# Conv3 with stationary weights in two 64-row halves, its sum with z taken transposed, in a fused convolution and token-layer kernel on 8 cores

## What was changed

Conv3's folded weights become the stationary operand: two matmuls with 64 rows each (rows 0 to 63 for one half of the tokens, 64 to 127 for the other) and 448 columns, into two banks, with the result channel by token. VectorE adds bias and the transposed z (`zt_sb`, still there from conv1) into `yc_sb`, TensorE transposes that back to tokens in seven transposes (`turn_back`), and VectorE takes the maximum with zero and adds x straight from PSUM. The eviction of conv2 becomes one operation over 128 partitions instead of two over 64. In VectorE's order `residual` 0 stands earlier, ahead of features 4; `z_sb` is free once it is transposed, while `zt_sb` is held until the sum is made.

```diff
-        w3_sb = sb("w3_sb", [P, NO, C])
+        w3_sb = sb("w3_sb", [P, C])
...
-        h2_sb = sb("h2_sb", [P, NJ, NO, NH // NJ])
+        h2_sb = sb("h2_sb", [P, NH])
+        yc_sb = sb("yc_sb", [P, NJ, P])
...
                 def conv3(g):
-                    v = g % RING
-                    pe.wait_ge(h2_ready, 2 * (g + 1))
+                    pe.wait_ge(h2_ready, g + 1)
                     if g == 0:
                         pe.wait_ge(setup_steps, CONV3_SETUP)
                     if g >= 1:
-                        pe.wait_ge(x1_steps, 2 * g - 1)
+                        pe.wait_ge(x1_ready, g)
+                    for o in range(NO):
+                        rows = slice(CM * o, CM * o + CM)
+                        last = nc.tensor.matmul(p3[:, 512 * o:512 * o + NH], w3_sb[rows], h2_sb[rows], start=True, stop=True)
+                    last.then_inc(c3_psum, 1)
+
+                def turn_back(g):
+
+
+                    pe.wait_ge(yc_ready, g + 1)
                     for j in range(NJ):
-                        for o in range(NO):
-                            last = nc.tensor.matmul(p3[CM * o:CM * o + CM, P * j:P * j + P], h2_sb[:, j, o], w3_sb[:, o],
-                                                    start=True, stop=True)
-                    last.then_inc(c3_psum, 1)
+                        last = nc.tensor.transpose(p3[:, P * j:P * j + P], yc_sb[:, j], ident)
+                    last.then_inc(x1_psum, 1)
...
                     if c > 0 and g >= GROUPS - LAST_FREE:
 
                         if c == 1:
-                            pe.wait_ge(x1_steps, 2 * GROUPS - 1)
+                            pe.wait_ge(x1_ready, GROUPS)
...
                     elif step < DRAINS:
                         at(step - 5, GROUPS, conv2, 0)
+                        at(step - 6, GROUPS, turn_back)
                         at(step - 8, GROUPS, features)
...
                     else:
                         at(step - 8, GROUPS, features)
                         at(step - 5, GROUPS, conv2, 0)
+                        at(step - 6, GROUPS, turn_back)
                         at(step - 10, GROUPS, outputs)
...
-                    for o in range(NO):
-                        rows = slice(CM * o, CM * o + CM)
-                        nc.scalar.activation(h2_sb[rows, :, o].rearrange("p j (a k) -> p j a k", k=NK),
-                                             p2[rows, 0:NH].rearrange("p (k j a) -> p j a k", k=NK, j=NJ), ACT.Relu,
-                                             scale=bn_scale[rows, BN_SCALE2:BN_SCALE2 + 1],
-                                             bias=bn_bias[rows, BN_SCALE2:BN_SCALE2 + 1]).then_inc(h2_ready, 1)
+                    nc.scalar.activation(h2_sb[:].rearrange("p (j a k) -> p j a k", j=NJ, k=NK),
+                                         p2[:, 0:NH].rearrange("p (k j a) -> p j a k", k=NK, j=NJ), ACT.Relu,
+                                         scale=bn_scale[:, BN_SCALE2:BN_SCALE2 + 1],
+                                         bias=bn_bias[:, BN_SCALE2:BN_SCALE2 + 1]).then_inc(h2_ready, 1)
...
                     if part == 0:
                         dve.wait_ge(c3_psum, g + 1)
-                        nc.vector.tensor_tensor(z, p3[:, 0:NT], z, ALU.add).then_inc(x1_steps, 1)
+                        for o in range(NO):
+                            last = nc.vector.scalar_tensor_tensor(yc_sb[:, :, 64 * o:64 * o + 64],
+                                                                  p3[:, 512 * o:512 * o + NH].rearrange("p (j a) -> p j a", j=NJ),
+                                                                  bn_bias[:, BN_SCALE3:BN_SCALE3 + 1], zt_sb[:, v, :, 64 * o:64 * o + 64],
+                                                                  ALU.add, ALU.add)
+                        last.then_inc(yc_ready, 1)
                     else:
-                        dve.wait_ge(x1_steps, 2 * g + 1)
+                        dve.wait_ge(x1_psum, g + 1)
                         if g >= RING:
                             dve.wait_ge(out_stored[v], 16 * pair)
-                        nc.vector.scalar_tensor_tensor(o_sb[:, v].rearrange("p j c -> p (j c)"), z, 0.0, x_sb[:, v].rearrange("p j c -> p (j c)"),
-                                                       ALU.max, ALU.add).then_inc(x1_steps, 1)
+                        nc.vector.scalar_tensor_tensor(o_sb[:, v].rearrange("p j c -> p (j c)"), p3[:, 0:NT], 0.0,
+                                                       x_sb[:, v].rearrange("p j c -> p (j c)"),
+                                                       ALU.max, ALU.add).then_inc(x1_ready, 1)
...
                         at(step - 12, GROUPS, post, 8)
+                        at(step - 6, 1, split_conv3)
+                        at(step - 7, GROUPS, residual, 0)
                         at(step - 9, GROUPS, features, 4)
                         at(step - 9, GROUPS, features, 5)
-                        at(step - 6, 1, split_conv3)
                         at(step - 9, GROUPS, features, 6)
                         at(step - 2, GROUPS, stats1, 2)
-                        at(step - 7, GROUPS, residual, 0)
                         at(step - 2, GROUPS, stats1, 3)
                         at(step - 7, GROUPS, residual, 1)
...
                     else:
                         at(step - 9, GROUPS, features, 3)
                         at(step - 3, GROUPS + BEHIND, inverse, 0)
+                        at(step - 7, GROUPS, residual, 0)
                         at(step - 9, GROUPS, features, 4)
                         at(step - 3, GROUPS + BEHIND, inverse, 1)
                         at(step - 9, GROUPS, features, 5)
...
                         at(step - 9, GROUPS, features, 6)
                         at(step - 3, GROUPS + BEHIND, inverse, 3)
                         at(step - 12, GROUPS, post, 5)
+                        at(step - 7, GROUPS, residual, 1)
                         at(step - 12, GROUPS, post, 6)
-                        at(step - 7, GROUPS, residual, 0)
                         at(step - 12, GROUPS, post, 7)
-                        at(step - 7, GROUPS, residual, 1)
                         at(step - 12, GROUPS, post, 8)
```

More of the change, by code:

```diff
@@ L136, in build @@
         bn_tmp = sb("bn_tmp", [P, 4])
-        diag = sb("diag", [P, 2 * C])
+        diag = sb("diag", [P, C])
         ones = sb("ones", [P, P])
-        w3_sb = sb("w3_sb", [P, NO, C])
+        w3_sb = sb("w3_sb", [P, C])
         l0_part = sb("l0_part", [FB, 3, 2 * 2 * U0], BF16)
@@ L227, in build @@
         c3_psum = sem("c3_psum")
-        x1_steps = sem("x1_steps")
+        yc_ready = sem("yc_ready")
+        x1_psum = sem("x1_psum")
+        x1_ready = sem("x1_ready")
         feat_steps = sem("feat_steps")
@@ L242, in build @@
         post_steps = sem("post_steps")
-        BN3_DIAG = 3
-        CONV3_SETUP = BN3_DIAG + 1 + 2 * NO
+        BN3_DIAG = 2
+        CONV3_SETUP = BN3_DIAG + 1
         N_SETUP = CONV3_SETUP + 9 + UNITS + 2
         N_BN = 5
-        N_CLEARED = 7
+        N_CLEARED = 6
         BN_SCALE1, BN_SCALE2, BN_SCALE3 = 0, 2, 3
@@ L278, in load @@
                     if g >= RING:
-                        sp.wait_ge(x1_steps, 2 * (g - RING + 1))
+                        sp.wait_ge(x1_ready, g - RING + 1)
                     sp.dma_start(x_sb[:, v].rearrange("p j c -> p (j c)"), x[g]).then_inc(x_loaded[v], 16)
@@ L334, in spread_conv3 @@
                     pe.wait_ge(setup_steps, BN3_DIAG)
-                    nc.tensor.matmul(p3[:, 0:2 * C], ones[:], diag[:], start=True, stop=True).then_inc(bn3_psum, 1)
+                    nc.tensor.matmul(p3[:, 0:C], ones[:], diag[:], start=True, stop=True).then_inc(bn3_psum, 1)
                 def transpose(g):
@@ L383, in conv2 @@
                         if g >= 1:
-                            pe.wait_ge(h2_ready, 2 * g)
+                            pe.wait_ge(h2_ready, g)
                     first = WSLOT * NK * v + WPAD + 2 * dx
@@ L419, in features @@
                     if g >= GROUPS - LAST_FREE:
-                        pe.wait_ge(h2_ready, 2 * GROUPS)
+                        pe.wait_ge(h2_ready, GROUPS)
                         pe.wait_ge(ft_ready, g)
@@ L553, in zt_out @@
                         act.wait_ge(c1_psum, g - RING + 1)
+                        act.wait_ge(yc_ready, g - RING + 1)
                     nc.scalar.copy(zt_sb[:, v].rearrange("p j t -> p (j t)"), pt[:, 0:NT]).then_inc(zt_ready, 1)
@@ L590, in normalise_act @@
                         if g >= RING:
-                            act.wait_ge(x1_steps, 2 * (g - RING + 1))
+                            act.wait_ge(zt_psum, g - RING + 1)
                     for j in range(1) if part == 0 else range(1, ACT_TILES):
@@ L702, in _ @@
                 nc.gpsimd.memset(feat[:], 0.0).then_inc(rings_cleared, 1)
-                nc.gpsimd.memset(h2_sb[:], 0.0).then_inc(rings_cleared, 1)
                 nc.gpsimd.memset(l0_sb[:], 0.0).then_inc(rings_cleared, 1)
@@ L750, in normalise @@
```

(21 more changed lines are left out.)

## The computation

```python
x = x + conv_block(ln_c(x))          # x: (32, 56, 56, 128) f32
t = tokens(x)
x = t + ffn(ln_t(t))

def conv_block(x):                   # here x is z, the normalised input
    h = relu(bn1(conv1x1(x, w1)))    # 128 -> 64 channels
    h = relu(bn2(conv3x3(h, w2)))    # 64 channels in 32 groups
    h = bn3(conv1x1(h, w3))          # 64 -> 128 channels: conv3
    return relu(h + x)               # z added before the relu
```

## Baseline

| | |
|---|---|
| median of 3 runs | 185.41 us (184.64 to 185.58) |
| the profiled execution's own time | 183.78 us |
| span of its slowest core | 182.0 us (cores 179.4 to 182.0) |
| TensorE busy | 159.3 us (88%) |
| VectorE busy | 144.7 us (80%) |
| ScalarE busy | 123.7 us (68%) |
| GpSimd busy | 83.6 us (46%) |
| share of the chain that ended last | PE 61%, ACT 14%, DVE 9%, DMA 7%, issue 4% |

### Profiler output for the unedited kernel

The page is one execution under the profiler, slowest core; times in us unless marked ns, Lnnn a source line. Parts: engine busy times, 40 slices in busy tenths (PEclk is TensorE's granted clock), DMA queues, the critical chain, the costliest instruction groups (busy, mean ns, idle before and its releaser), DMA issues.

```text
span 182.0 us, 4384 instructions; the slowest of 8 cores (179.4 to 182.0 us)
## 1 busy us (share of the span) xinstructions
PE 159.3 (88%) x1410; PEld 92.1 (51%) x1410; DVE 144.7 (80%) x642; ACT 123.7 (68%) x261; POOL 83.6 (46%) x197
## 2 busy tenths in 40 slices
PE   7908869998999999999999999999999989666950
PEld 3304533554374655556374755646474737444730
DVE  0365599688989799897979899796999897999153
ACT  3034886769597969596978967686865666888420
POOL 8446550424507566481918467392826453052000
PEclk9995899999999999999999999999999999999685
DMA  5980174044050505232340304022222020221313
GB/s 113 250 286 10 45 189 120 3 152 151 7 147 8 148 4 145 100 104 62 111 138 37 120 0 150 6 103 51 102 49 101 5 103 0 104 87 74 142 51 152
DMA packets 6582, 16.98 MB, mean 93 GB/s; under 512 B 928, under 2 KB 2848, under 8 KB 6560
## 3 DMA queue, kind: packets, MB, share of 16 engines
q1 hardware_dynamic: 6272, 16.00, 27.7%
q10 hardware_dynamic: 288, 0.71, 1.6%
HBM read 7.13 MB, written 6.42 MB: 74 GB/s over the span
## 4 chain that ended last, share of the span: by engine, by line
PE 61%; ACT 14%; DVE 9%; DMA 7%; issue 4%; POOL 2%; SPq 1%; DVEq 0%; ACTq 0%; POOLq 0%
PE p L392 17%; PE pm L463 15%; PE p L409 10%; DMA x_sb<-x_dram 5%; PE p L367 5%; PE ph L449 5%; PE pt L350 4%; PE p L480 3%; ACT h_sb L580 3%; ACT win L568 3%; ACT zt_sb L554 2%; ACT z_sb L593 2%; ACT o_sb L607 2%; DMA win<-win 2%; PE ph L426 1%
## 5 line engine op out<-in xcount | busy, mean ns | idle before, releaser
L463 PE MATMUL pm<-h_sb,late_sb 123*126 123x256 f32 (+1 forms) x168 | 41.1, 369 | 5.8 <-ACT h_sb L634 5.8
L724 POOL TENSOR_SCALAR rs_sb<-stats 128x14 f32<-128x14 f32 x19 | 4.5, 237 | 75.2 <-DVE rs_sb L890 75.2
L392 PE MATMUL p<-win,late_sb 128*32 128x448 f32 x336 | 38.4, 547 | 0.5 <-DMA win<-win 0.4
L741 POOL TENSOR_SCALAR o_sb<-o_sb,rs_sb 128x128 f32<-128x128 f32 x68 | 36.6, 549 | 0.6 <-DVE feat L937 0.6
L626 ACT ACTIVATE h_sb<-ph 123x512 f32<-123x512 f32 (+1 forms) x39 | 20.3, 520 | 19.8 <-PE ph L449 19.6
L463 PEld LDWEIGHTS pm<-h_sb,late_sb 123*126 123x126 f32 x168 | 27.2, 195 | 10.3 <-ACT h_sb L634 6.8
L755 POOL TENSOR_SCALAR z_sb<-x_sb,rs_sb 128x128 f32<-128x128 f32 x56 | 28.5, 520 | 2.7 <-POOL rs_sb L728 2.7
L845 DVE BATCH_NORM_STATS2 stats<-x_sb 128x6 f32<-128x256 f32 x56 | 22.0, 411 | 7.4 <-DMA early_sb<-early_dram 5.6
L409 PE MATMUL p<-w_sb,h_sb 128*64 128x128 f32 x392 | 24.5, 276 | 0.9 <-ACT h_sb L580 0.7
L580 ACT ACTIVATE h_sb<-p,bn_bias,bn_scale 64x448 f32<-64x448 f32 x28 | 20.2, 721 | 6.7 <-PE p L392 6.0
L593 ACT ACTIVATE z_sb<-x_sb,rs_sb 128x128 f32<-128x128 f32 x42 | 18.2, 485 | 8.3 <-POOL rs_sb L728 8.3
(11 more groups left out here) (93 smaller groups left out, 237.5 us busy)
## 6 DMA issues: line engine op xcount, KB each, us to landing
x_sb<-x_dram SPq DMA_DIRECT2D x14, 448.0 KB, 4.0
out_dram<-o_sb SPq DMA_DIRECT2D x14, 448.0 KB, 2.5
win<-win SPq DMA_DIRECT2D x24, 114.0 KB, 2.9
late_sb<-late_dram ACTq DMA_DIRECT2D x1, 544.0 KB, 10.0
win<-win SPq DMA_DIRECT2D x4, 85.5 KB, 2.4
early_sb<-early_dram ACTq DMA_DIRECT2D x1, 145.0 KB, 6.0
```

Source lines behind the costliest of these rows:

```text
L392: last = nc.tensor.matmul(p2[32 * b:32 * b + 32, 0:NH].rearrange("p (k a) -> p k a", k=NK), v2_sb[:, h, dx + 1, HALF * o:HALF * o + HALF], ...
L463: last = nc.tensor.matmul(ph1[0:UNITS * U1, first:first + n], l1_sb[:, p], h0_sb[:, c, n * p:n * p + n], start=(p == 0), stop=(p == 1))
L741: last = nc.gpsimd.tensor_scalar(o_sb[:, v, j], o_sb[:, v, j], rs_sb[:, w, 2, NJ + j:NJ + j + 1], rs_sb[:, w, 1, NJ + j:NJ + j + 1], ALU.m ...
```

## Expected

The prediction took TensorE, back to back at about 10.4 us per group, as the bound, with VectorE nearly full. Its terms, -2.5 -0.5 +5 = +2 us, gave 187.5 us, range 183.5 to 191.5.

## Measured

The edit cost 6.2% of the run time.

The changed kernel takes 196.97 us (median of 4 runs, 195.79 to 197.17) where the kernel before took 185.38: 1.062 times as long, with a 95% interval of 1.057 to 1.067. That is 11.6 us slower.

A forecast was written before the change was run, and what follows sets the result against it.

The forecast's parts named there:

- -0.5 us at the start: First groups, before the middle order: a gain of 0.5 us, counted without a separate reason.
- -2.5 in the middle: Eight groups of the middle order: 0.31 us saved per group on TensorE, 2.5 us in all.
- +5 in the late order: Groups 8 to 13: five periods, 48 us in sum, become about 53 through VectorE's stalls, a loss of 5 us.
- the last feature would come 1.2 us later: Late order: residual 0 ahead of features 4 to 6 delays the last feature, done at 105.99, by 1.2 us.
- VectorE would stall about 1.7 us before residual 1: Late order: VectorE waits about 1.7 us for the new transposes, after about 0.6 us of other work.
- The 0.44 us that it took as VectorE's room: Late order: VectorE's wait for ScalarE per group, 0.44 us, counted as all that was spare for the stall.
- The saving on TensorE: Conv3: 28 matmuls of 1.68 us replaced by 0.45 us plus transposes of 0.92, saving 0.31 us per group.
- the two row halves run together: New conv3: its two 448-column matmuls run at once in 0.45 us; one after the other, they lose 0.14.
- TensorE back to back is the bound in the middle: From about 40 to 144 us: TensorE works back to back, one group about every 10.4 us.
- the middle had room for the round trip: Middle order: VectorE's 1.25 us of waiting per group holds the new round trip.
- The forecast's way to the other side: Late stalls fit existing waits of the last groups or halve, middle saving stays: 183.5 us; chance of faster 0.22.

## Review

### Why the prediction was wrong

**The measured outcome and its main cause.** The change made the kernel 11.6 us slower, 196.97 us where 187.5 (183.5 to 191.5) was forecast. The direction was right and the size far off. The main cause is not conv3's new form nor its round trip through VectorE and back to TensorE, but VectorE's new order in the last steps: residual 0, the first half of the sum, needs conv3 of the current step, and was moved ahead of features 4 to 6 and of the last parts of the scales, which needed no conv3. With that order alone put back, and the round trip kept, the kernel took 188.47 us, and the six periods of the late order (from conv3 of group 7 to conv3 of group 13) 58.5 us instead of 65.9 (58.2 before the change). With residual 0 alone moved in the old kernel, without any new conv3, they took 65.1 us, and the kernel 192.86 where the old kernel took 184.72 beside it.

**Why the order costs so much.** VectorE takes its list in turn. At residual 0 of groups 7 to 10 it waited 0.3 to 1.2 us for conv3, with the features still behind it (not at the last three groups, where TensorE was later by its own wait). TensorE, whose step begins with the transposes of the features, then waited for the last feature (0.85 and 0.52 us, later 1.41). VectorE then waited 1.88 us for the turned-back tokens (0.66 the first time), with `post` behind that, and TensorE in two periods another 0.87 us for `post` before the transposes of z. Each wait is short, but together they close a circle from conv3 to conv3 of up to 12.4 us, where TensorE's work had filled 10.4 us without a gap. The circle can be opened on either engine: with VectorE's new order kept and TensorE transposing the tokens back before the features, the six periods took 60.4 us and the kernel 191.57.

**The steps that failed, term by term.** The prediction added three terms: -0.5 us at the start, -2.5 in the middle and +5 in the late order, +2 in all. On the slowest cores the start cost 2.9 us, 0.4 of them ahead of group 0. The middle cost 0.2. The five late periods that the sum counted cost 6.7, the late period before them, which it did not count, 1.0, and the stretch behind the last group, for which it had no term, 2.2. That is 13.0 us between the two profiled spans.

**The late loss, and what it was put down to.** This is the largest miss: 9.9 us with the stretch behind the last group, where +5 was counted. The prediction did see that the last feature would come 1.2 us later, and that VectorE would stall about 1.7 us before residual 1; 1.88 was measured. It then counted that stall as the price of the round trip. Taking the stall away, with residual 1 reading data that was already there and standing late enough not to disturb GpSimd, brought the late periods only from 65.9 to 64.5 us. What was missing in the sum are the waits before residual 0 and before z's transposes, and the question what period the circle has when every link waits for the one before. The 0.44 us that it took as VectorE's room in the late order was one group's wait; those of the others were 0.4 to 1.7 us. The stretch behind the last group cost 1.6 us more than before at full clock, and 2.3 more again on the six cores where TensorE's granted clock fell to 0.50.

**The saving on TensorE was mis-sized.** The prediction read 28 matmuls for the old conv3 and 0.45 us for the new one, for a saving of 0.31 us per group and 2.5 us in the middle. The program has 14 matmuls there: the trace has two records for each f32 matmul, and one for each transpose. The new conv3 is two matmuls, four records, 0.95 us; with 0.92 us of transposes it comes to 1.87 us against 1.68 (1.78 in the middle, where the transposes take 0.82). That the two row halves run together was right: they take 0.95 us, and conv2's four matmuls of the same 448 columns, in four column groups, 0.89; one after the other the two would take about twice that, by estimate from these two numbers. The four middle periods took 41.0 us instead of 40.8: no gain. The saved eviction on ScalarE (0.72 us per group) bought nothing in the middle, where TensorE had worked without a gap before the change too.

**The start went the other way.** Forecast was a gain of 0.5 us, without a reason given. The filling, from conv3 of group 0 to that of group 3, lost 2.5 us on the slowest core and 1.6 by the medians of the cores. Residual 1 ends later, the load of x for a later group waits for it in SyncE's queue, the window-row copies stand behind that load, and conv2 waits for the copies. With copies and load exchanged the filling fell to 22.3 us, from 23.0 to 23.7, and the kernel took 194.72 us, 2.25 us less; on top of the old late order the exchange gave 1.85 us more (186.62).

**What held.** TensorE back to back is the bound in the middle, and the middle had room for the round trip. With VectorE's late order and the queue put right the kernel with the new form is 1.9 us above the kernel before (1.007, 1.003 to 1.011). The exchange in the queue was not run in the kernel before, so this is not yet a comparison at equal queue order. The forecast's way to the other side, late stalls that fit into waits which the last groups already have, is what happened with the old order: VectorE still waited 12.1 us in all for the turned-back tokens, and the late groups lost 0.3 us. What part of the last 1.9 us is the longer sum on VectorE (1.27 instead of 1.08 us), what the added link in the drain, and what the earlier place of residual 0 in the middle steps, was not measured apart.

### What to carry to other kernels

In a software pipeline in which each engine works through its list in order, look first at what an operation that waits is moved in front of: work that others need and that was ready. Add up the whole circle between the engines, not each wait. A queue that holds a load waiting for a late result also holds everything behind the load. To judge a change that comes with a new order, run the old kernel with the new order and the new kernel with the old one: here those two runs found the cause, and taking away the longest wait in the list did not. And compare the spans core by core: the slowest core can owe some 2 us to a stretch at half clock that others do not have.

### What the runs showed of the hardware

GpSimd's operation on 14 columns took 1.47 us instead of 0.28 when VectorE began an addition with two operands in SBUF just after it, and ended 0.25 us behind that addition. In the changed kernel, where that addition reads one operand from PSUM, GpSimd's busy time fell from 83.6 to 71.5 us for the same work less one memset of 0.8 us (its operations on o_sb from 549 to 456 ns). With that addition alone put back to two operands in SBUF it was 85.8 us. The Trainium skill, page "SBUF — State Buffer", section "SBUF: two separate sides", says that such a VectorE operation and a GpSimd operation that reads SBUF lock one pair of ports against each other for a whole instruction. The times agree with a lock of that kind. The page also says that whichever starts first gets the pair; here the GpSimd operation is recorded 0.14 us ahead of the addition and was still the one held, and the measurement decides.

Two f32 matmuls of 64 rows, on the upper and the lower half of the array and into two banks, took 0.95 us together. By the Trainium skill, page "TensorE: Matmul & The Clock Gate", section "Part 3: Packing small matmuls — row/col tiling", matmuls that fill only a part of the array's rows or columns can be placed on tiles of it and run at the same time; the trace agrees.

TensorE's granted clock fell to 0.50 on single cores in stretches of some microseconds, after waits of TensorE: after 2.06 us in one kernel, after 2.65 us in another, and at the end of the changed kernel after waits of 0.41, 1.21 and 0.99 us. The same waits left it at 1.00 on other cores of the same execution. At 0.50 eight records of conv2 took 1.72 us instead of 0.96, and the cores with the fall lost 1.5 to 2.9 us.
